# P5 ahead of P6 in the last double, T4 made in two halves around the read of P6, and block rows 136 numbers apart

**Profile.** How to read it: one execution, slowest core, us unless ns; L and a number is a source line. 1 busy time by engine, 2 the same in 40 slices (tenths; PEclk the granted TensorE clock), 3 DMA queues, 4 the chain that set the end, 5 groups by cost and what they waited for, 6 DMA issues and landing times.

```text
span 174.3 us, 2764 instructions
## 1 busy us (share of the span) xinstructions
PE 165.2 (95%) x914; PEld 138.0 (79%) x914; DVE 137.8 (79%) x180; ACT 71.8 (41%) x68; POOL 37.0 (21%) x43
## 2 busy tenths in 40 slices
PE   7699999999999989999999999999999999997991
PEld 2287988988887769988798889887998899885881
DVE  4643673996999899859997799679977998599651
ACT  3210898451691218820691259223862260214000
POOL 4230420004140244007130244014400540000000
PEclk9999999999999999999999999999999999999999
DMA  5576778787798977498877889896988575505006
GB/s 200 137 146 205 304 156 195 145 204 175 111 337 251 258 178 293 101 253 214 207 251 166 252 143 331 243 257 112 285 248 226 88 264 113 127 25 219 0 0 241
DMA packets 27485, 33.38 MB, mean 191 GB/s; under 512 B 3536, under 2 KB 19856, under 8 KB 27472
## 3 DMA queue, kind: packets, MB, share of 16 engines
q1 hardware_dynamic: 22176, 25.63, 54.2%
q10 hardware_dynamic: 4912, 6.78, 14.3%
q0 software_dynamic: 384, 0.81, 2.2%
HBM read 10.06 MB, written 8.40 MB: 106 GB/s over the span
## 4 chain that ended last, share of the span: by engine, by line
PE 74%; DVE 7%; DMA 7%; ACTq 3%; SPq 3%; issue 3%; ACT 0%; DVEq 0%
PE ps_A L827 23%; PE ps_conv L808 15%; PE ps_C L827 12%; PE ps_conv L785 9%; PE ps_B L827 4%; DMA taps_nat<-weight 3%; SPq L231 3%; DVE sums L622 3%; DVE lo L632 3%; DMA x_nat<-x 2%; PE ps_B L844 2%; PE ps_A L844 2%; PE ps_C L844 2%; ACTq L464 2%; DMA y_sum<-y_two 2%
## 5 line engine op out<-in xcount | busy, mean ns | idle before, releaser
L485 ACT CAST hi<-sums 128x1024 fp32r<-128x1024 f32 x14 | 14.7, 1050 | 45.1 <-DVE sums L622 33.9
L643 DVE SCALAR_TENSOR_TENSOR x_nat<-ps_A,scale_col,x_nat 128x512 f32<-128x512 f32 x27 | 20.2, 748 | 15.4 <-PE ps_A L827 14.7
L401 POOL TENSOR_TENSOR set<-x_blk 128x512 f32<-128x512 f32 x12 | 16.8, 1416 | 69.4 <-DMA x_blk<-x_phase 69.4
L442 ACT COPY x_phase<-x_nat 128x1032 f32<-128x1032 f32 x13 | 27.2, 2133 | 1.8 <-DMA x_nat<-x 1.8
L827 PE MATMUL ps_A<-sign_T,hi 128*128 128x512 f32 x80 | 22.5, 403 | 1.2 <-DVE x_nat L643 1.1
L485 ACT CAST hi<-y_sum 128x1024 fp32r<-128x1024 f32 (+1 forms) x14 | 11.7, 833 | 26.5 <-DMA y_sum<-y_two 19.1
L827 PE MATMUL ps_A<-sign_T,lo 128*128 128x512 f32 x80 | 21.9, 395 | 0.0
L827 PEld LDWEIGHTS ps_A<-sign_T,hi 128*128 128x128 f32 x80 | 14.5, 189 | 4.8 <-issue 2.0
L827 PEld LDWEIGHTS ps_A<-sign_T,lo 128*128 128x128 f32 x80 | 15.0, 189 | 3.8 <-DVE lo L632 0.3
L808 PEld LDWEIGHTS ps_conv<-toeplitz,set 128*128 128x128 f32 x144 | 16.9, 192 | 0.9 <-issue 0.4
L808 PE MATMUL ps_conv<-toeplitz,w_bytes 128*128 128x128 f32 x144 | 17.2, 276 | 0.4 <-DVE y_two L596 0.4
(11 more groups left out here) (108 smaller groups left out, 236.9 us busy)
## 6 DMA issues: line engine op xcount, KB each, us to landing
x_nat<-x SPq DMA_DIRECT2D x16, 512.0 KB, 4.3
out<-x_nat SPq DMA_DIRECT2D x15, 512.0 KB, 4.8
x_blk<-x_phase SPq DMA_DIRECT2D x118, 64.5 KB, 3.0
y_sum<-y_two ACTq DMA_DIRECT2D x48, 128.0 KB, 3.3
w_bytes<-w_bool SPq DMA_DIRECT2D x2, 512.0 KB, 6.7
shift<-shift_dram POOLq DMA_DIRECT2D x2, 256.0 KB, 4.2
x_blk<-x_phase ACTq DMA_DIRECT2D x6, 64.5 KB, 3.8
x_blk<-x_phase POOLq DMA_DIRECT2D x4, 64.5 KB, 3.0
```

What stands on the lines that cost most here:

```text
L401: nc.gpsimd.tensor_tensor(dif[r][:, e], x_blk[r][:, :, e:e + M:2], x_blk[r][:, :, e + 1:e + 1 + M:2][:, :, 0:K], ALU.subtract).then_inc(di ...
L442: nc.scalar.copy(x_phase[r][:, :, 0:M + 1], line(d, r, 0, PAD + L + PAD).rearrange("r (m q) -> r q m", q=B)).then_inc(phase_ok[r], B)
L485: nc.scalar.copy(parts(hi_all, k), group(k)).then_inc(hi_ok[k], 1)
L643: nc.vector.scalar_tensor_tensor(there, bank[b], scale2_col[:, :], there, ALU.mult, ALU.add).then_inc(summed[k], 1)
```

**Old kernel.**

| | us |
|---|---|
| median of 3 runs | 175.66 (175.09 to 176.96) |
| the profiled execution, its own time | 176.22 |
| its span in the trace | 174.3 |

**Task.**

```python
out = lax.conv_general_dilated(x, weight, window_strides=(1,), padding=[(4, 4)], feature_group_count=4)
out = out + (c @ c_weight.T)[:, :, None] + bias[None, :, None]
w = kernel.astype(x.dtype) * 2.0 - 1.0
return x + scale * (out @ w)
```

**Change tried.** In the last double P5 is issued ahead of P6. VectorE makes the first half of T4 ahead of the read of P6 as before, and the second half after the read of P6 and the low part of S34. The rows of `x_blk` lie 136 numbers apart; the numbers in use are the same 129.

```diff
--- before.py
+++ after.py
@@ -30,7 +30,7 @@
 M = L // B
 K = M // 2
 PITCH = 136
-BLK_PITCH = 130
+BLK_PITCH = 136
 PAIRS = N * C // P
 DOUBLES = PAIRS // 2
 SLOTS = 12
@@ -706,12 +706,11 @@
                 plain_sum("E")
                 low_part("S12", 1)
 
-            def last_signs():
+            def last_signs(u):
 
                 dve.wait_ge(sign_ok["B21"], KH)
                 dve.wait_ge(plain_done, len(PLAIN))
-                for u in (slice(0, KH // 2), slice(KH // 2, KH)):
-                    sign_sums("T4", plain("B21", u), ALU.subtract, plain("T2", u), u)
+                sign_sums("T4", plain("B21", u), ALU.subtract, plain("T2", u), u)
 
             def step(d):
                 if d > 1:
@@ -727,9 +726,11 @@
                 if runs(d, 2):
                     fast_y(d + 1, 1)
                 if d == 1:
-                    last_signs()
+                    last_signs(slice(0, KH // 2))
                 sum_up("C12_A", d)
                 low_part("S34", d)
+                if d == 1:
+                    last_signs(slice(KH // 2, KH))
                 sum_up("C22_C", d)
                 sum_up("C22_A", d)
                 if last(d):
@@ -854,8 +855,11 @@
                 if runs(d, 2):
                     fast_conv(d + 1, 0)
                     fast_conv(d + 1, 1)
+                if last(d):
+                    product("P5", d, bank["C"], True, False, "C12_C")
                 product("P6", d, bank["A"], False, False, "C11_P1", 1)
-                product("P5", d, bank["C"], True, False, "C12_C")
+                if not last(d):
+                    product("P5", d, bank["C"], True, False, "C12_C")
                 product("P7", d, bank["A"], False, False, "C12_A", 1)
                 product("P3", d, bank["C"], False, True, "C22_C", 1)
                 if last(d):
```

**Forecast.** From 65.40 to 152.56 us the chain was taken as TensorE work alone, so only double 1 and the last double could pay: 175.66 - 0.3 - 0.1 = 175.3 us, range 174.5 to 176.1.

**After the run.** Change in run time: -0.48%.

| | before | after |
|---|---|---|
| median, us | 175.47 (174.41 to 176.96, 22 runs) | 174.87 (173.85 to 176.56, 22 runs) |
| ratio, 95% interval | | 0.9952 (0.9934 to 0.997) |
| profiled execution: its time, its span, us | 176.22, 174.3 | 174.09, 172.2 |

What follows compares the result with a forecast made beforehand.

Steps and rivals of the forecast that it cites:

- 0.3 us for double 1: Double 1: with half of T4 behind lo, all behind it runs up to 0.3 us sooner; 0.3 us gain counted.
- the wait of P7: Double 1: P7 starts 0.15 us late, at 56.86, behind the read of P6; moving half of T4 removes this.
- The wait of P1 of double 2: Start of double 2: P1 waits 0.69 us for the read of P4, which can run up to 0.3 us sooner.
- 0.1 was forecast: Double 1: the moved half of T4 delays the read of P5, so TensorE keeps about 0.1 us of 0.3.
- That P3 would wait for the read of P5: Double 1: the moved half of T4 delays the read of P5, on which P3 depends.
- What the prediction left out: GpSimd: Reads and writes of blocks outside TensorE, GpSimd (21% busy) above all: not in the chain beyond 65.40; nothing counted.
- The last double: Last double: P5 first hides P6's 1.06 us wait, but P7 then waits; wait moved, not removed, 0.1 us gained.
- waits a little: Last double: P7, starting at about 164.65 against 164.84, then waits a little for lo of S34; no size given.
- The pitch: Block rows: the pitch of 136 changes addresses, not bytes; no gain counted.

**Why the prediction was right: the place, with a gain in double 1 larger than counted.**

**Direction and range.** Forecast were 175.3 us, a gain of 0.4 us, within 1%. Measured are 174.87 us and a ratio of 0.9952 (0.9934 to 0.997), some 0.84 us (0.5 to 1.2). Direction and range were right; the gain is about twice the one forecast.

**The main cause.** The gain comes in the main from double 1, where VectorE makes the sign sums T4, once, and now makes them in two halves. That edit alone gave a ratio of 0.9965 (0.994 to 0.999). It puts the read of P6 and lo of S34 ahead of 1.2 us of T4, so P7 starts without a wait, the read of P7 starts 0.5 us sooner (5.93 us behind the start of P6 against 6.43 or 6.44 in all five traces with whole T4), and P1 of double 2 no longer waits for the read of P4. The intervals leave room for a part from elsewhere: with the pitch alone the ratio was 0.9983, with an interval down to 0.9958. With the second half of T4 left out altogether the ratio was 0.9988 (0.9951 to 1.0025), which neither bears the cause out nor speaks against it; in its one trace P6 of double 1 to P1 of double 2 took 11.47 us, against 11.58 and 11.60 with T4 in halves.

**The step that was mis-sized: 0.3 us for double 1.** Even against the traces of whole T4 in which GpSimd gets in the way least, the way from P6 of double 1 to P1 of double 2 fell from 12.03 or 12.05 us to 11.58 or 11.60, 0.45 us. The prediction took the wait of P7 at the idle time that the profile prints, 0.15 us. The rows of TensorE in before, lo of P6, hi of P5, and lo of P7:

```profile
53.75 1.10 PE L827 MATMUL ps_A<-sign_T,lo 128*128 128x512 f32 x4
...
54.68 1.09 PE L827 MATMUL ps_C<-sign_T,hi 128*128 128x512 f32 x4
...
57.94 1.19 PE L827 MATMUL ps_A<-sign_T,lo 128*128 128x512 f32 x4
```

P5 starts at 54.68 and P7 at 56.86, 2.18 us where a product takes 1.86: the wait cost 0.32 us. Where nothing is missing, a product starts 0.17 us before the one ahead has ended by its row (54.68 against 53.75 + 1.10 = 54.85); the printed idle time counts from that end and leaves the 0.17 out. The wait of P1 of double 2 was likewise 0.85 us and not 0.69 (65.40 - 62.69 = 2.71 behind P2). Inside P7 the step from its first half to its second took 1.08 us (57.94 - 56.86) and not 0.92, as in P5, as it waited for lo of S34; after a stop that step is 1.01 us even where nothing is missing (57.52 to 58.53 in P3 of after).

The terms, with T4 whole and T4 in halves: the start of P5 to that of P4 fell from 6.16 us (whole T4, P5 first in the last double) to 5.91 (after), so TensorE kept 0.25 us where 0.1 was forecast. P2 to P1 of double 2 fell from 2.09 to 1.86, another 0.23. That P3 would wait for the read of P5 was right: it starts 57.52 - 55.40 = 2.12 us behind P7. But that is no more than the 2.11 us (58.97 - 56.86) which P7 took before, when it waited for lo of S34, so the start of P3 gave nothing back; after its stop P3 itself took 1.93 us (57.52 to 59.45) and not 1.86, which is all that was given back.

**What the prediction left out: GpSimd.** It counted nothing for it, as it is not in the chain of waits beyond 65.40 us. But in the profiled execution of before VectorE's lo of A took 2.03 us where it takes 1.21 or 1.22 in the seven other traces. GpSimd's differences, which also read two operands of SBUF, had begun 0.10 us ahead of it, and the instructions of the two engines waited for each other in turn:

```profile
59.74 1.04 POOL L401 TENSOR_TENSOR set<-x_blk 128x512 f32<-128x512 f32 x1 [9.20 <-DMA x_blk<-x_phase]
...
59.84 2.03 DVE L632 TENSOR_TENSOR lo<-y_sum,hi 128x1024 fp32r<-128x1024 f32 x1
...
60.75 2.04 POOL L401 TENSOR_TENSOR set<-x_blk 128x512 f32<-128x512 f32 x1
...
61.79 1.54 DVE L622 TENSOR_TENSOR sums<-y_sum 128x512 f32<-128x512 f32 x1
```

These are GpSimd's two differences (POOL) and VectorE's lo and sum of before; alone they take 1.04, 1.04, 1.21 and 0.68 us. Each of the last three is drawn out by 0.8 to 1.0 us. The Trainium skill, page "SBUF — State Buffer", section "Who interferes with whom", says that a VectorE instruction with two inputs in SBUF contends with a GpSimd instruction that reads SBUF, that the ports the two share are an exclusive lock, and that issue order decides who blocks. The trace agrees: GpSimd's first difference, which began first, took its 1.04 us, and VectorE's lo 2.03 against 1.22. With whole T4 the same program of double 1 needed 5.60, 5.61, 6.23 and 6.42 us from the read of P7 to P1 of double 2, so this contention is worth up to 0.8 us from one execution to the next. It was there in every trace: where lo took 1.22 us and the distance was short, VectorE's sum behind it still took 1.53 us where it takes 0.68 alone. In both traces with T4 in halves the distance was short, 5.65 and 5.67. Whether the halves make the bad collision rarer, or two traces were lucky, stays open: two traces can't tell it. They do not make the kernel immune to it: of after the read of P4 ends at 62.97 and P1 of double 2 starts at 63.17, 0.20 us later, where a P1 that waits for this read starts 0.14 us behind it (65.26 and 65.40 in before); so only 0.06 us were to spare. The measured 0.84 us lies between 0.45, the gain with the mild collision on both sides, and 1.28, the gain against the trace of before with the worst one (12.86 - 11.58). What makes up the rest above 0.45, collisions, the pitch or the noise of the ratio, is not shown.

Delaying GpSimd's differences until lo was made did not settle it either: lo took 1.22 us, but VectorE's next sum then waited 1.09 us, and the time had a ratio of 0.9976 (0.9948 to 1.0004).

**The last double.** Forecast was that the wait moves from P6 to P7 and 0.1 us is gained. It moved, and nothing was gained: with P5 ahead of P6 alone the ratio was 0.9998 (0.9968 to 1.0028), P7 waited 0.93 us, and P1 to P3 took 8.74 us, as with the old order. P7 did start sooner behind P1, 6.68 us against 6.87, as forecast; the 0.2 us was lost again inside P7, whose second half waits for lo of S34, and which took 2.06 us to P3 and not 1.86. The "waits a little" of the prediction was that 0.2 us.

**The pitch.** Nothing was counted. With the pitch alone the ratio was 0.9983 (0.9958 to 1.0007), and its trace shows the transfers landing after 2.9 us against 3.0. Neither a gain nor its absence is shown to better than 0.4%.

**Two single traces.** The spans fell by 2.1 us, 174.3 to 172.2. Of it 1.15 us lie ahead of the first moved instruction, 1.08 us (12.66 - 11.58) in double 1; from P1 of double 2 to P1 of the last double it is 92.57 and 92.69 us, and behind that 16.3 in both. In the eight traces that long middle stretch, which the change leaves alone but for the pitch, goes from 92.47 to 93.15 us, nearly as much as the whole gain. Who reads the gain off the two spans takes it at more than twice its size.

**What to carry to other kernels.**

Where two products accumulate in one bank with a read between them, look at what fills the time of that read: to move the filler only moves the wait. A one-off piece of vector work is best cut so that the reads which TensorE waits for go between the pieces. Price such a wait by the distance between the starts of two products, not by the idle time printed. When two traces are compared, measure from an instruction just ahead of the change, and hold a row that is slow in one trace against other executions before it is given a cause.

**What the runs showed of the hardware.**

In an unbroken stream of matmuls a product started 0.17 us before the last rows of the one ahead had ended, so a wait printed as 0.15 us pushed the next product back by 0.32 us, and one printed as 0.69 by 0.85. After a stop the first half of a product took 1.01 us and not 0.92 or 0.93.

A VectorE instruction with two SBUF operands that met GpSimd's differences was not slowed in part but waited its turn: 1.21 us became 2.03, while the GpSimd instruction that had begun first kept its 1.04; 0.68 became 1.53. A read of a bank (one SBUF and one PSUM operand) inside 2.6 us of GpSimd kept its 0.74 us, in the kernel with only T4 in halves. The start of the kernel, up to P6 of double 1, varied by 1.3 us between the eight traces.
